# One drive and one scan instruction per step over three channel tiles, in place of two of each

## The diff under test

The list `groups` has one entry over all three tiles where it had two. Each step then gives one `tensor_tensor` of 1536 columns and one `tensor_tensor_scan` of 1536 columns. Their semaphores are `driven` and `scanned`, which the other engines already waited on; the two semaphores of the first group are gone. The drive of a step now waits for the scan of the step before, and the scan for the drive of its own step. The code of `main` is unchanged.

```diff
-        driven_ab, driven, scanned_ab, scanned = sem("driven_ab"), sem("driven"), sem("scanned_ab"), sem("scanned")
+        driven, scanned = sem("driven"), sem("scanned")
...
-            groups = ((slice(0, 2), driven_ab, scanned_ab), (slice(2, TILES), driven, scanned))
+            groups = ((slice(0, TILES), driven, scanned),)
```

## The computation

```python
B, C, H, W = (4, 96, 64, 64)
DN = 2 * C     # channels of the scan
N = 16         # states
K = 4          # directions
def step(h, inp):
    u_l, d_l, B_l, C_l = inp
    dA = jnp.exp(d_l[..., None] * A)
    h = h * dA + (d_l * u_l)[..., None] * B_l[:, :, None, :]
    y = jnp.einsum('bkdn,bkn->bkd', h, C_l)
    return (h, y)
```

## The kernel as it stood

| What | Value |
|---|---|
| median of 3 runs (lowest to highest) | 1905.9 us (1903.71 to 1909.08) |
| span of the profiled execution, slowest core | 1905.6 us |
| spans of the 8 cores | 1898.3 to 1905.6 us |
| VectorE (DVE) busy | 1704.3 us, 89% |
| TensorE (PE) busy | 1342.9 us, 70% |
| GpSimd (POOL) busy | 1136.9 us, 60% |
| ScalarE (ACT) busy | 972.3 us, 51% |
| scans, line 751 (DVE) | x512, 866.0 us busy, 0.6 us idle before them |
| drives, line 738 (DVE) | x512, 461.3 us busy, 14.6 us idle before them |
| products with `c_all`, line 851 (POOL) | x256, 915.3 us busy, 526.5 us idle before them, for the scan |
| first and last start of a scan | 106.1 and 1711.6 us |

### Its profile

How to read it: one execution, slowest core, us unless ns; L and a number is a source line. 1 busy time by engine, 2 the same in 40 slices (tenths; PEclk the granted TensorE clock), 3 DMA queues, 4 the chain that set the end, 5 groups by cost and what they waited for, 6 DMA issues and landing times. The chain is left out here.

```text
span 1905.6 us, 12322 instructions; the slowest of 8 cores (1898.3 to 1905.6 us)
## 1 busy us (share of the span) xinstructions
PE 1342.9 (70%) x3330; PEld 323.6 (17%) x3330; DVE 1704.3 (89%) x1402; ACT 972.3 (51%) x1639; POOL 1136.9 (60%) x437
## 2 busy tenths in 40 slices
PE   0665868777777767776967777777777675684787
PEld 0211111111111111111211111111111111110333
DVE  1179999999999999999999999999999999993283
ACT  2454555555464546455644555554645564440484
POOL 1256667657665666566754776567756776660242
PEclk9867889787988788778877778878887787785798
DMA  4120111111211121111100121112111211002000
GB/s 117 26 62 22 28 46 29 44 23 27 57 30 37 26 51 29 44 23 36 47 22 22 31 52 41 26 27 47 29 44 23 51 29 45 22 0 50 2 1 18
DMA packets 28640, 65.92 MB, mean 35 GB/s; under 512 B 7701, under 2 KB 12153, under 8 KB 28442
## 3 DMA queue, kind: packets, MB, share of 16 engines
q1 hardware_dynamic: 28570, 65.13, 14.8%
HBM read 8.81 MB, written 2.55 MB: 6 GB/s over the span
## 5 line engine op out<-in xcount | busy, mean ns | idle before, releaser
L851 POOL TENSOR_TENSOR hs<-hs,c_all 128x1536 f32<-128x1536 f32 x256 | 915.3, 3575 | 526.5 <-DVE hs L751 526.5
L751 DVE TENSOR_TENSOR_SCAN hs<-decay,drive 128x1024 f32<-128x1024 f32 (+1 forms) x512 | 866.0, 1729 | 0.6 <-ACT decay L575 0.3
L575 ACT ACTIVATE decay<-dd,a_neg 128x504 f32<-128x504 f32 x768 | 493.1, 705 | 694.1 <-DVE hs L751 688.2
L738 DVE TENSOR_TENSOR drive<-dd,b_bank 128x1024 f32<-128x1024 f32 (+1 forms) x512 | 461.3, 943 | 14.6 <-DMA dd<-stage 9.7
L423 PE MATMUL y_a<-hs,fold 128*64 128x512 f32 x1024 | 437.0, 940 | 1.8 <-POOL hs L851 0.9
L409 PE MATMUL b_bank<-rows,sel_b 96*128 96x512 bf16 x256 | 118.7, 464 | 402.3 <-DVE drive L738 400.9
L423 PE MATMUL y_b<-hs,fold 128*64 128x512 f32 x512 | 215.4, 928 | 0.0
L464 PE MATMUL work<-pad,w_tap 97*128 97x512 f32 x270 | 164.5, 749 | 11.6 <-ACT stage L647 8.7
L409 PEld LDWEIGHTS b_bank<-rows,sel_b 96*128 96x128 bf16 x256 | 25.4, 99 | 766.5 <-DVE drive L738 687.8
L582 ACT ACTIVATE c_all<-c_bank 128x512 f32<-128x512 f32 x256 | 147.5, 576 | 15.0 <-PE c_bank L392 14.8
L786 DVE TENSOR_TENSOR stage<-lg,stage 128x512 f32<-128x512 f32 x48 | 133.3, 2777 | 0.0
(11 more groups left out here) (175 smaller groups left out, 1120.7 us busy)
## 6 DMA issues: line engine op xcount, KB each, us to landing
dd<-stage SPq DMA_DIRECT2D x192, 256.0 KB, 4.4
rows<-parts SPq DMA_DIRECT2D x96, 32.0 KB, 1.9
image<-in_x SPq DMA_DIRECT2D x4, 384.0 KB, 6.7
act_scratch<-hs SPq DMA_DIRECT2D x1, 1536.0 KB, 9.1
hact<-act_scratch SPq DMA_DIRECT2D x8, 192.0 KB, 2.7
hprep<-act_scratch SPq DMA_DIRECT2D x7, 192.0 KB, 2.5
strips<-field_scratch SPq DMA_DIRECT2D x4, 286.0 KB, 5.3
tokens_out<-tok_out SPq DMA_DIRECT2D x4, 192.0 KB, 2.4
```

What stands on the lines that cost most here:

```text
L575: i = act.activation(dst[:, :, lo:hi], src[:, :, lo:hi], ACT.Exp, scale=a_neg[:, k, t, n:n + 1])
L738: dve.tensor_tensor(drive[:, tiles, :], dd[:, place_no(c, k) % PLACES, tiles, 1, :], b_bank[:, :].rearrange("p (o t) -> p o t", o=1).broad ...
L751: dve.tensor_tensor_scan(dst, dec, drv, 0.0, ALU.mult, ALU.add).then_inc(scan_done, 1)
L851: pool.tensor_tensor(r, r, c_all[:, at(c, NS, s) % CRING, :].rearrange("p (o t) -> p o t", o=1).broadcast_to([128, TILES, T]), ALU.mult).t ...
```

## Expected

The prediction took VectorE's drives and scans in a row as the bound; lost overlap and waits of 0.03 us gave +14, +14 and -2 us, together +26 us, so 1931 us, range 1912 to 1946.

## Timing with the edit

The edit cost 5.5% of the run time.

| Kernel | median, us | runs | ratio to before, 95% interval |
|---|---|---|---|
| before | 1904.8 | 1902.9 to 1909.1 | |
| with the change | 2009.6 | 2007.6 to 2011.8 | 1.0546 (1.0531 to 1.0562) |

The kernel became 104.8 us slower, four times the 26 us that were forecast. The profiled execution took 2010.1 us on its slowest core. VectorE was busy for 1748.5 us, 87% of the span.

A forecast was written before the change was run, and what follows sets the result against it.

The forecast's parts named there:

- the 26 us that were forecast: Sum over the scan loop: +14 us for drives, +14 us for scans followed by a drive, -2 us beside side work.
- 14, 12 and 0 us: Drives +14 us over 256 steps; scans +14 us in 152 steps and -2 us in 104; side work not counted.
- the overlap that narrow ones have: On VectorE, each narrow drive or scan starts some 0.08 us before its forerunner ends; the change was to lose that.
- The durations of the wide instructions: On VectorE, one instruction over 1536 columns should take about 1.74 us for a drive and 3.36 us for a scan.
- VectorE set the pace: VectorE, busy 89% of the span and hardly idle before drives and scans, sets what the kernel pays per step.
- The term that was mis-sized: Where VectorE waits for its own last result, the next drive or scan starts 0.03 us after the end.
- The rival that was named: Wide instructions still start inside their forerunner's tail: 4.94 us a step against 5.01, 1888 us; faster by over 0.3%: chance 0.07.

## Afterwards

### Why the prediction was wrong

The kernel became 104.8 us slower because each drive and scan now waits for the instruction right in front of it. On core 1 the scan stage grew by 102 us: 44 us between the drives' starts and the scans', 24 us from the scans' starts onward, and 34 us in side work that lost time to GpSimd at the new pace. The forecast had 14, 12 and 0 us for these three.

**What held.** The forecast was slower, because wide instructions lose the overlap that narrow ones have, each waiting for the one right in front. That is the main cause. The kernel with its two drives and two scans per step, and only their waits moved to the instruction right in front (close waits), took 2037.1 us against 1905.4 us; the changed kernel, 2009.6 us, lies below it. The durations of the wide instructions, forecast as 1.74 and 3.36 us, came out as 1.76 and 3.35 us. VectorE set the pace as assumed: it was busy for 87% of the span.

**The term that was mis-sized.** The forecast took the distance from the end of one instruction to the start of one that waits for it as 0.03 us, read from two 1-column instructions in the set-up. In the changed kernel it is 0.13 to 0.14 us ahead of 249 of the 256 scans and 0.10 to 0.11 us ahead of 140 of the 162 drives that follow a scan directly (the forecast had counted 152 such drives, as side work is missing at some steps). From the drives' starts to the scans' the stage lost 44 us where 14 were forecast, and from the scans' starts onward 24 us where 12 were. The 0.03 us wasn't a property of small instructions. There, the wait was carried by the waiting instruction; in the changed kernel it stands in a separate wait instruction ahead of it. That one starts 0.04 us after VectorE's last result and lasts 0.02 us, or 0.05 us with a second wait in it, and the drive or scan starts 0.04 us after its end. With the wait on VectorE's own result issued first, and so carried by the instruction, the wide kernel showed 0.03 to 0.04 us and took 1972.6 us instead of 2009.6 us. On core 1 the two parts were then 18 and 11 us, where 14 and 12 us were forecast. With the distance near the size that was assumed, the sum nearly comes out; the distance was the mis-sized term.

The Trainium skill, in Perfetto Trace Analysis, section Identifying Dependency Chains, says that instructions which wait on multiple engines may have EventSemaphore instructions, with the additional waits, inserted ahead of them. The traces here have them: a scan of the changed kernel, which waits on VectorE, TensorE and ScalarE, has one. In VectorE: DVE Perf Modes, section The DRAIN you can't avoid, the Trainium skill reports that eight `tensor_copy` took the same time with a semaphore after each as with one after the last alone, so that the semaphore cost nothing extra there. In this kernel the waits did cost time: close waits without any other change took 131.7 us (34 us of it in side work), and the order of the waits 37.0 us. The measurement decides.

**The term that was missing.** The forecast took side work as unchanged. On core 1 it took 34.2 us more, because 11 more of its instructions of 0.7 to 1.1 us waited for GpSimd's product of `hs` and `c_all` and took 3.9 to 4.3 us. With that product cut to 8 columns in both kernels, none of them took over 2.5 us, side work differed by 0.3 us, and the wide kernel was 56.6 us slower than the narrow one instead of 104.8 us (in the scan stage of core 1, 65.3 us instead of 102.1). The trace of before showed the price already: line 786 had a mean of 2777 ns but took 0.68 us at some places, which marks a contest that a change of pace can turn. All five kernels with close waits and full products, wide or narrow, with one such wait or both, had 74 side instructions of over 2.5 us on each core, against 63 or 64 before.

The Trainium skill, in SBUF — State Buffer, section Who interferes with whom, says that a VectorE instruction with two SBUF inputs contends with a GpSimd instruction that reads SBUF, and that the port pair they share is an exclusive lock. The rows agree: line 786, with two SBUF inputs, took 3.9 us beside the product, and line 779, which reads PSUM and SBUF, 0.67 us. What decides the contest at the places that turned isn't settled: in both traces the product starts 0.16 us after the side instruction of line 784, which runs just ahead of line 786, and the outcome differs. To the nanosecond the distances do shift: over all cores the product starts 150 to 164 ns behind line 784 before, and 161 to 165 ns after. Line 786 went first 64 times before, always at 161 ns or less, but at those same distances the product went first over 200 times, so the distance alone doesn't decide it.

**The rival that was named.** The forecast's way to a faster kernel was that wide instructions go on overlapping, as none of them would be held by its wait. They didn't overlap: the next one started 0.13 to 0.14 us after a drive's end, and 0.10 to 0.11 us after a scan's. Merging does save something, as the narrow and wide kernels with the same close waits show: 2037.1 - 2009.6 = 27.5 us. The change buys these 27.5 us with waits that cost 131.7 us.

### What to carry to other kernels

On an engine that is never idle, two interleaved chains of half-size instructions, each waiting for the one two ahead, can beat one chain of whole ones: here each lost overlap cost 0.08 us and each hole up to 0.14 us, at one or two places a step, while the saved starts were worth 27.5 us in all, 0.11 us a step. Where an instruction must wait for the one right before it on its own engine, make that wait the one that the instruction carries (here: issue it first), and let the waits that are long met go ahead of it. Before changing the pace of a loop, look for instructions whose duration comes in two sizes; their sum can move with the pace alone.

### What was not expected of the hardware

- The distance between dependent VectorE instructions was 0.03 to 0.04 us with the wait for the forerunner carried by the instruction, whatever the size (1 column or 1536). It was 0.10 to 0.11 us with that wait alone in a separate wait instruction, and 0.13 to 0.14 us with a second, long met wait beside it.
- The same contest between VectorE's line 786 and GpSimd's product can go either way: 0.68 us and 4.42 us, or 3.94 us and 3.81 us. Slowing the step by either close wait turned it the second way, at 10 or 11 places a core, with 34 us in all.
